# Tile 0 of x goes over ScalarE's DMA queue, and the first half of K's weights comes in one transfer

## The diff under test

Tile 0 of x is loaded by a DMA that ScalarE issues as its first instruction, instead of by SyncE's first. K's first half (256 KB) comes in one transfer instead of two of 128 KB, and tile 0's first product against it is one matmul of 512 columns instead of two of 256. SyncE so issues two DMAs fewer ahead of K's second half. The order of the work on the engines stays otherwise as it was.

```diff
-            def load_first(half, part=0, parts=1):
-                cols = slice(half * KV + part * KV // parts, half * KV + (part + 1) * KV // parts)
-                sp.dma_start(w_raw[:, W_K, cols], w_attn[W_K][:, cols]).then_inc(first_loaded[half + 2 * part], 16)
+            def load_first(half):
+                sp.dma_start(first_half(half), w_attn[W_K][:, half * KV:(half + 1) * KV]).then_inc(first_loaded[half], 16)
...
-            load_x(0)
             load_x(1, 3)
-            load_first(0, 0, 2)
-            load_first(0, 1, 2)
+            load_first(0)
             load_first(1)
...
-            def full_first(name):
-                until_free(pe, name)
+            def full(name, half, first=False, last=False):
+                if first:
+                    until_free(pe, name)
                 pe.wait_ge(x_copied, through(X_FULL, tile_of(name)))
-                for part, loaded in enumerate((first_loaded[0], first_loaded[2])):
-                    pe.wait_ge(loaded, 16)
-                    cols = slice(part * KV // 2, (part + 1) * KV // 2)
-                    nc.tensor.matmul(ps(name)[:, cols], x_full[:, X_FULL.index(tile_of(name)), 0], first_half(0)[:, cols],
-                                     start=part == 0, stop=False, skip_group_check=True)
+                pe.wait_ge(first_loaded[half], 16)
+                mm = nc.tensor.matmul(ps(name), x_full[:, X_FULL.index(tile_of(name)), half], first_half(half),
+                                      start=first, stop=last)
...
-            full_first("k0")
+            full("k0", 0, first=True)
...
         @block.scalar
         def _(act):
             s = nc.scalar
+            act.dma_start(x_in[:, 0], x[:, 0:DM]).then_inc(x_loaded[0], 16)
             act.wait_ge(round_set, 1)
             s.activation(warm, neg_round, ACT.Tanh)
...
             def split_first(half):
                 act.wait_ge(first_loaded[half], 16)
-                if half == 0:
-                    act.wait_ge(first_loaded[2], 16)
```

More of the change, by code:

```diff
@@ L173, in build @@
         rope_loaded = sem("rope_loaded")
-        first_loaded = [sem(n) for n in ("first_loaded0_left", "first_loaded1", "first_loaded0_right")]
+        first_loaded = [sem(f"first_loaded{half}") for half in range(CT)]
         w_loaded = [sem(f"w_loaded{i}") for i in range(W_CHUNKS)]
@@ L341, in product @@
                 mm = nc.tensor.matmul(ps(name), xt[:, s, half, columns(tile_of(name))], weights(low, chunk_of(name), half),
-                                      start=first, stop=last, skip_group_check=name == "k0")
+                                      start=first, stop=last)
                 if last:
                     mm.then_inc(projected, 1)
-            def full_first(name):
-                until_free(pe, name)
+            def full(name, half, first=False, last=False):
+                if first:
+                    until_free(pe, name)
                 pe.wait_ge(x_copied, through(X_FULL, tile_of(name)))
-                for part, loaded in enumerate((first_loaded[0], first_loaded[2])):
-                    pe.wait_ge(loaded, 16)
-                    cols = slice(part * KV // 2, (part + 1) * KV // 2)
-                    nc.tensor.matmul(ps(name)[:, cols], x_full[:, X_FULL.index(tile_of(name)), 0], first_half(0)[:, cols],
-                                     start=part == 0, stop=False, skip_group_check=True)
+                pe.wait_ge(first_loaded[half], 16)
+                mm = nc.tensor.matmul(ps(name), x_full[:, X_FULL.index(tile_of(name)), half], first_half(half),
+                                      start=first, stop=last)
+                if last:
+                    mm.then_inc(projected, 1)
             def high(name, halves=(0, 1), last=False):
```

## The computation

```python
def attn(x, Wq, Wk, Wv, Wo):               # 16 heads, 4 KV heads, head size 128
    q, k, v = heads(x @ Wq.T), heads(x @ Wk.T), heads(x @ Wv.T)
    q, k = rope(q), rope(k)
    qf, kf = elu(q) + 1.0, elu(k) + 1.0    # k and v are repeated for 4 heads each
    # causal linear attention, one step for each position
    state = state + k_s[..., :, None] * v_s[..., None, :]
    z = z + k_s
    num, den = q_s @ state, (q_s @ z) + EPS
    return (num / den) @ Wo.T

def ffn(x, W_up, W_gate, W_down):          # weights made ternary, times their mean magnitude
    return (silu(x @ tern(W_up).T) * (x @ tern(W_gate).T)) @ tern(W_down).T

xn = layernorm(x)                          # x is (2, 512, 256)
out = x + attn(xn, Wq, Wk, Wv, Wo) + ffn(xn, W_up, W_gate, W_down)
```

## Baseline

| | |
|---|---|
| median of 3 runs | 60.78 us (60.33 to 60.98) |
| the profiled execution's own time | 60.56 us |
| its span, slowest core (core 3) | 58.7 us |
| spans of the 8 cores | 57.6 to 58.7 us |
| granted TensorE clock | 0.995 to 1.000 of full speed |
| TensorE busy | 53.9 us, 92% |
| VectorE busy | 40.2 us, 68% |
| ScalarE busy | 43.0 us, 73% |
| GpSimd busy | 41.2 us, 70% |
| DMA | 9.36 MB, mean 159 GB/s |

### Profiler output for the unedited kernel

One profiled execution on the slowest core, in us unless ns is written; L12 is line 12 of the kernel. 1 busy time (PEld: TensorE's weight loads), 2 busy tenths in 40 slices (PEclk: granted clock), 3 DMA queues, 4 the chain that ended last, 5 costly groups with the idle time before them and its releaser, 6 DMA issues.

```text
span 58.7 us, 996 instructions; the slowest of 8 cores (57.6 to 58.7 us)
## 1 busy us (share of the span) xinstructions
PE 53.9 (92%) x327; PEld 44.4 (76%) x327; DVE 40.2 (68%) x82; ACT 43.0 (73%) x62; POOL 41.2 (70%) x38
## 2 busy tenths in 40 slices
PE   0999879999999999999999999999999999999920
PEld 0436546787758677898799999899798989999900
DVE  3062973559999799999999398479928679345020
ACT  4500648542999999999999999999999999840000
POOL 5200064999979999993098999999999999940000
PEclk9999999999999999999999999999999999999999
DMA  0392999999999999989998300000000000000002
GB/s 0 110 253 46 268 361 356 243 299 318 360 349 338 341 285 329 313 257 366 343 318 285 123 11 6 0 0 0 11 0 0 0 0 0 0 0 0 0 0 89
DMA packets 2740, 9.36 MB, mean 159 GB/s; under 512 B 304, under 2 KB 816, under 8 KB 2352
## 3 DMA queue, kind: packets, MB, share of 16 engines
q1 hardware_dynamic: 2736, 9.31, 50.6%
HBM read 9.18 MB, written 0.13 MB: 159 GB/s over the span
## 4 chain that ended last, share of the span: by engine, by line
PE 66%; DMA 17%; SPq 5%; ACT 4%; DVE 2%; issue 1%
DMA w_raw<-w_attn 17%; PE bank L341 16%; PE bank L453 10%; PE bank L447 7%; PE bank L477 6%; PE bank L439 6%; PE bank L400 5%; PE bank L430 5%; PE bank L408 4%; PE bank L496 3%; PE bank L415 3%; SPq L294 2%; ACT w_split L787 2%; PE bank L422 1%; SPq L290 1%; DVE feat L643 1%
## 5 line engine op out<-in xcount | busy, mean ns | idle before, releaser
L918 POOL TENSOR_TENSOR w_split<-w_raw,w_split 128x1024 fp32r<-128x1024 f32 x9 | 21.4, 2407 | 0.3 <-ACT w_split L787 0.3
L341 PE MATMUL bank<-w_split,xt 128*128 128x512 f32 x69 | 18.0, 405 | 0.1
L341 PEld LDWEIGHTS bank<-w_split,xt 128*128 128x128 f32 x69 | 12.3, 188 | 4.0 <-DVE feat L643 0.8
L787 ACT ACTIVATE w_split<-w_raw 128x1024 fp32r<-128x1024 f32 x9 | 9.4, 1056 | 2.6 <-DMA w_raw<-w_attn 2.6
L922 POOL TENSOR_TENSOR turned_split<-feat,turned_split 128x512 fp32r<-128x512 f32 x5 | 6.4, 1281 | 2.6 <-ACT turned_split L840 2.5
L453 PE MATMUL bank<-w_split 128*128 128x256 f32 x48 | 6.9, 287 | 0.0
L634 DVE TENSOR_TENSOR bank<-bank,rope_all 128x512 f32<-128x512 f32 x8 | 5.6, 694 | 1.4 <-PE bank L341 1.4
L453 PEld LDWEIGHTS bank<-w_split 128*128 128x128 f32 x48 | 6.2, 190 | 0.2
L950 POOL TENSOR_SCALAR t_raw<-t_raw,inverse 128x2048 f32<-128x2048 f32 x3 | 6.0, 1986 | 0.2 <-DVE inverse L656 0.2
L825 ACT ACTIVATE tern<-t_raw,neg_round 128x2048 fp32r<-128x2048 f32 x3 | 6.0, 2008 | 0.0
L821 ACT ACTIVATE tern<-t_raw 128x2048 fp32r<-128x2048 f32 x3 | 5.8, 1923 | 0.0
(11 more groups left out here) (75 smaller groups left out, 95.0 us busy)
## 6 DMA issues: line engine op xcount, KB each, us to landing
w_raw<-w_attn SPq DMA_DIRECT2D x9, 512.0 KB, 12.0
t_raw<-w_ffn SPq DMA_DIRECT2D x3, 1024.0 KB, 17.4
x_in<-x SPq DMA_DIRECT2D x1, 384.0 KB, 3.3
rope_all<-rope SPq DMA_DIRECT2D x1, 258.0 KB, 6.7
w_raw<-w_attn SPq DMA_DIRECT2D x2, 128.0 KB, 6.2
w_raw<-w_attn SPq DMA_DIRECT2D x1, 256.0 KB, 6.3
x_in<-x SPq DMA_DIRECT2D x1, 128.0 KB, 2.5
out<-x_in SPq DMA_DIRECT2D x1, 128.0 KB, 1.7
```

The source lines that it names most:

```text
L341: mm = nc.tensor.matmul(ps(name), xt[:, s, half, columns(tile_of(name))], weights(low, chunk_of(name), half), start=first, stop=last, skip ...
L787: s.activation(split(0, i), w_raw[:, i], ACT.Copy).then_inc(w_hi[i], 1)
L918: p.tensor_tensor(split(1, i), w_raw[:, i], raw(split(0, i)), ALU.subtract).then_inc(w_lo[i], 1)
```

## Expected

The prediction took TensorE to bound the kernel from 17.2 us on, with SyncE's queue and a weight chunk before that. Vanished waits and perhaps 0.1 us from a later chunk gave 60.78 - 0.45, about 60.3 us, range 59.7 to 61.2 us.

## On the chip

The kernel now needs 3.6% more time.

The changed kernel takes 62.82 us (median of 4, 62.57 to 63.71) against 60.55 us (median of 4, 60.21 to 60.98) for the kernel before, run beside it: a ratio of 1.036, with a 95% interval of 1.030 to 1.043. It is slower by 3.6%. Ratios, and the medians of spans further down, leave disturbed executions out, so a ratio is not always the quotient of the two medians.

What follows compares the result with a forecast made beforehand.

Steps and rivals of the forecast that it cites:

- the way to a slower kernel: Kernel start: tile 0 lands with the whole 512 KB, first transposes slip 0.3 to 0.5 us, 61.2 us; slower by over 1%: 0.15.
- a slack of 0.58 us: Kernel start: centred tile 0 ready at 4.32 us, taken by TensorE at 4.90 after warm-ups; landing 0.58 us late costs nothing.
- the halves of K keep their 6.2 us from issue to landing: Early weight loads: K's first half, issued 0.9 us sooner, still lands 6.2 us after issue, at about 7.5 us.
- ScalarE's and TensorE's waits for the first half: Before K's first products: idle times of 0.43 us (ScalarE) and 0.35 us (TensorE) both vanish, giving 0.35 to 0.43 us.
- the turned tiles: Before K's first products: the transposed tiles of x do not move and become the limit once the load waits vanish.
- the sum of 0.45 us: Whole kernel: 0.35 to 0.43 us from the vanished waits, perhaps 0.1 us from a later weight chunk; 60.78 - 0.45.
- TensorE sets the rest from 17.2 us on: From 17.2 us to the end: the chain of waits is nearly all TensorE, so only an earlier start shortens the kernel.

## Afterwards

### Why the prediction was wrong

**Main cause.** The changed kernel is 3.6% slower because tile 0 of x, on which all early work hangs, arrives 1.3 to 2.4 us later, core by core. It is issued at the same moment, but now on a second queue beside SyncE's, which at that moment starts the other three tiles, with K's first half behind them. In one queue the 128 KB had been served ahead of the 384 KB and landed 2.5 us after its issue; in two, both landed together, 4.8 and 4.7 us after theirs (slowest core of each kernel). Moving tile 0 alone, with K's two transfers kept, took 62.58 us against 60.93 (ratio 1.027, 1.009 to 1.045). Merging K's transfers alone took 60.63 against 60.93 (0.989, 0.969 to 1.010). With nothing else of its core in flight, tile 0 came over ScalarE's queue at 3.07 to 3.19 us on every core, so that queue is not slow. With tile 0 back at the head of SyncE's queue and the other three tiles on ScalarE's instead, it was late again on four cores, at up to 6.15 us, and the kernel took 62.95 us against 60.76 (ratio 1.035); the spans of its four late cores were 59.6 to 60.4 us, those of the others 57.3 to 58.2. What costs is that tile 0 and the other tiles start at once on two queues; which of the two holds tile 0 made no difference that the times show.

The Trainium skill, in "DMA: Bandwidth & Descriptors", section "Queues, rings and completion order", says that each DMA engine takes turns between the queues that it has work for, a packet at a time. The traces agree in kind. The DMA records of core 5 of the changed kernel have tile 0 as 128 pieces (the profile calls them packets) of 1 KB that start between 2.69 and 5.17 us, among the other tiles' 128 pieces of 3 KB, which start between 1.96 and 4.96 us. On core 3 of the kernel before, all pieces of tile 0 had started by 2.71 us and the first of 3 KB started at 2.82. Turns between the two transfers of x alone don't account for the whole delay: core 5 had moved as much as the 512 KB of x by 4.2 us, and the tile came at 5.6. The 2 KB pieces of K's first half, which start at 3.63 us, were among the rest by then; what share of the delay is theirs no run separates.

**That tile 0 might land with the whole 512 KB of x, too late for TensorE,** was in the prediction, as the way to a slower kernel, with transposes 0.3 to 0.5 us late and 61.2 us. The mechanism was the right one, but the forecast of 60.3 us had no term for it, and that is the step that failed: the late arrival of tile 0 was put at nothing, as lying within a slack of 0.58 us between the centred tile and the end of the warm-up matmuls. The slack was nearly right. From its statistics to its transposes the late tile needed 1.18 us, so of the time up to 4.90 us, when TensorE took it before, 0.43 us was to spare. But the tile came 2.36 us later (5.65 us on the slowest core against 3.29 on the slowest core before), and 2.36 less 0.43 is the 1.93 us by which the first transposes slipped, from 4.90 to 6.83. Even the way to a slower kernel had them slip by 0.3 to 0.5 us only. No row of the trace before shows what a transfer takes beside one on another queue, but it did hold a bound. On its slowest core the other tiles' 384 KB landed at about 4.5 us (issue 1.22 plus 3.3), and on cores 1, 2, 5 and 7 at 6.2 to 6.6 us (5.0 to 5.4 us after issue). A tile 0 that lands with the whole of x could so be expected anywhere from 4.3 to 6.6 us, and in the changed kernel it came at 4.50 to 5.65. The prediction read the rows of one core; it named the danger, and gave it too small a size, and that only in its way to a slower kernel.

**The clock was missing from the prediction.** On the slowest core TensorE finished its warm-ups at 5.1 us and idled 1.72 us, and then ten matmuls of 256 columns took 2.13 us of the chain of waits, which is 1.2 GHz; they spanned 2.34 us, where without that gap they had spanned 1.63. K's first product spanned 1.92 us. Core 7 of the same execution ran both at 2.4 GHz, in 1.25 and 1.02 us:

```profile
5.22 0.43 DVE L606 BATCH_NORM_STATS2 stats<-x_in 128x6 f32<-128x256 f32 x1 [3.61 <-DMA x_in<-x]
...
6.64 1.25 PE L325 MATMUL bank<-state 128*128 128x256 bf16 x10
...
8.75 1.02 PE L348 MATMUL bank<-w_raw,x_full 128*128 128x512 f32 x2
...
10.00 0.47 PE L338 MATMUL bank<-w_split,xt 128*128 128x512 f32 x1
```

On core 3 the clock had already risen, and the records show it fall back after the idle stretch. Busy time in each microsecond on that core, with the granted clock in the column after POOL (0.50 is 1.2 GHz; 1.00 is 2.4 GHz once the clock has risen):

```profile
core 3: us, PE busy (x) PEld busy (x) DVE busy (x) ACT busy (x) POOL busy (x), PEclk, DMA share, GB/s
5.00:6.00 1.00, 0.00 (x0) 0.00 (x0) 0.36 (x1) 0.00 (x0) 0.00 (x0) 1.00 0.70 173
6.00:7.00 1.00, 0.18 (x2) 0.21 (x3) 0.60 (x3) 0.00 (x0) 0.00 (x0) 1.00 0.89 306
7.00:8.00 1.00, 1.00 (x9) 0.84 (x8) 0.74 (x2) 0.28 (x1) 0.00 (x0) 0.79 1.05 356
8.00:9.00 1.00, 0.97 (x6) 0.41 (x4) 0.93 (x5) 0.65 (x2) 0.00 (x0) 0.50 1.06 363
...
11.00:12.00 1.00, 1.00 (x8) 0.77 (x6) 0.12 (x1) 0.54 (x2) 0.20 (x1) 1.00 1.03 295
```

TensorE did nothing from 4.7 to 6.8 us, and the clock was at half from within the slice at 7 us until 11. From tile 0's statistics to K's first split product core 5 (1.2 GHz, by its columns and times) needed 6.19 us (5.65 to 11.84) and core 7 (2.4 GHz) 4.78 us (5.22 to 10.00), so by this estimate the clock cost core 5 some 1.4 us beyond the late tile. The Trainium skill, in "TensorE: Matmul & The Clock Gate", section "What's actually happening", says that 1.2 GHz is the default and that activity releases the higher clock; the rows agree. With four more warm-up matmuls the wait for tile 0 shrank to 0.72 us at most, the matmuls behind it ran at 2.4 GHz and the slowest span fell by 1.0 us in the median, but the time only from 62.82 to 62.53 us (ratio to the kernel before 1.031, 1.018 to 1.043). With twelve warm-ups and one TensorE instruction less than in the changed kernel it was 63.06 us (1.037, 1.030 to 1.044). So the clock is a cost that the traces show on late cores; that it is a part of the measured 3.6% was not shown.

**The weights.** That the halves of K keep their 6.2 us from issue to landing and so arrive 0.9 us sooner was right on the slowest core: they landed after 6.2 and 6.5 us, with their first issue at 1.22. That ScalarE's and TensorE's waits for the first half, 0.43 and 0.35 us, vanish came true as well, but in the changed kernel that is no test of it: the turned tiles, said to stay where they are, moved by 1.9 us, and whatever waited for them no longer waited for weights. With K's transfers merged and tile 0 left at the head of SyncE's queue, the first product began at 7.50 us instead of 8.00 on core 3, but still waited 0.27 and 0.30 us for its load on two other cores; the sum of 0.45 us that was predicted lies inside that run's interval (0.969 to 1.010), which is too wide to confirm it.

**That TensorE sets the rest from 17.2 us on** was right. From the start of the long run of 56 products (13.02 us) to the end of the span the changed kernel needs 47.7 us on core 5; in the kernel before, core 2 has the same run of 56 at 9.87 us and needs 47.8. Whatever delays that start is paid in full. The slowest core before was one that stood a while at 17 us for the late weight chunk; that wait is gone, and it is why the span grew by 2.0 us only, where the first split product was 2.57 us later (9.27 to 11.84 us).

### What to carry to other kernels

In this kernel the order of one queue worked as a priority. At its head tile 0 was there at 3.03 to 3.50 us; with a second queue started beside it the tile came up to 2.4 us later, though it was issued at the same moment. Before a load is moved to another queue, ask what will then be in flight with it, read on every core when all of that lands, and count with that landing, not with the issue time. Where a tile gates the start of a kernel whose rest is one saturated engine, 0.9 us of earlier issue for the loads behind it bought less than the tile's place at the head.

### What the runs showed of the hardware

The cores fall into pairs. In the changed kernel tile 0 came on one of the cores 0 and 1, of 2 and 3, of 4 and 5, and of 6 and 7 at 4.50 to 4.83 us, and on its neighbour at 5.22 to 5.65. The same split, one at 4.83 us or earlier and one at 5.15 or later, holds for every pair of the kernel with tile 0's move alone (4.37 to 4.66, and 5.15 to 5.98) and of the one with the roles swapped (3.65 to 3.94, and 5.21 to 6.15), though not always with the same core ahead. It is not a law: with twelve warm-up matmuls and five fill matmuls of 512 columns cores 6 and 7 both had the tile late, at 5.83 and 5.77 us. In the kernel before and with tile 0 alone in flight tile 0 shows no such split, but the 384 KB behind it do in the kernel before: they landed 3.1 to 3.3 us after issue on cores 0, 3 and 4 and 5.0 to 5.2 us on their neighbours 1, 2 and 5. Two neighbours seem to contend for something; what it is no run here tells.

The weights' landing was not set by the traffic of their core in one stretch of the kernel before. K's three transfers were issued from 1.70 us on, and core 3 moved next to nothing between 4 and 5 us (last column, GB/s; the one before is the busy share of its DMA engines). What held them stays open.

```profile
4.00:5.00 1.00, 1.00 (x4) 0.48 (x3) 0.32 (x1) 0.00 (x0) 0.00 (x0) 1.00 0.03 12
5.00:6.00 1.00, 1.00 (x7) 0.76 (x6) 0.43 (x2) 0.00 (x0) 0.00 (x0) 1.00 0.45 82
```

With twelve warm-up matmuls in place of eight the time exceeds the slowest core's span by 2.0 to 3.4 us, where in the other kernels it is 1.8 to 1.9. A span is then no measure of the time.

The granted clock of the profile can read 1.00 while TensorE runs at 1.2 GHz: on core 5 of the changed kernel it does so (mean 0.999) while ten matmuls of 256 columns take 2.13 us. The fall on core 3, from a level already risen, it does show.
